# Decoder layer on eight cores: score blocks issued across a set's banks, a narrower window mask, new orders on four engines

## The chip, the cores and the metric

The kernel runs on the eight NeuronCores of one Trainium2 chip. Each core works on its own eight batch rows with its own copy of the weights; the cores don't talk to each other. The metric is device time in microseconds of the slowest core. The engines of a core run independently and meet at semaphores: TensorE (PE: matrix products into PSUM, which has eight banks), VectorE (DVE), ScalarE (ACT), GpSimd (POOL) and SyncE (SP, which here only starts transfers).

## The reference, cut to what matters

x is (64, 128, 128), the context (64, 77, 128); 16 heads of width 8. Three blocks follow each other:

```python
x = x + self_attention(layernorm(x))     # each query sees itself and the 63 keys before it
x = x + cross_attention(layernorm(x), ctx, mask * -100)   # 77 keys, biases on q, k, v, out
z = layernorm(x); zp = z shifted by one token
x = x + sigmoid((mu_r * z + (1 - mu_r) * zp) @ W_r) * (square(relu((mu_k * z + (1 - mu_k) * zp) @ W_k)) @ W_v)
```

Both attentions are softmax attentions over all 16 heads; the layer norms have no scale and no shift.

## The kernel before, in words

A core's eight batch rows are four pairs (p = 0 to 3, b = 0, 1 within the pair). A unit is (s, p) with s = 0 for self and 1 for cross attention. The 16 heads are split over r = 0 to 3: the four heads of group r have their 32 channels at partitions 32r to 32r + 31, and PE uses them as a tile of 32 rows of its array (`tile_position=(32 * r, ...)`).

**Scores are made twice.** A max bank `("M", s, p, b, r, n)` has queries as partitions; DVE reduces it to negative maxima (`take_max`). After eight of them (`split_max`, then PE's `turn_max`, then DVE's `take_maxT`) the unit's `shift` is ready. An exp bank `("E", ...)` has keys as partitions; ACT exponentiates it (`exp`), and PE's `attend` multiplies it with the values. `turn_sums`, `normalize`, `turn_att`, `take_attT`, `project_o` and `add_x1` or `add_x2` end the unit.

**Self scores go in blocks.** Because of the window only a band of keys counts. A bank is made in four blocks a of 32 partitions, each in its own column tile (`BLOCK * a`), so a self bank uses four 32 x 32 tiles of the array that share their rows. A max bank has, per block, a bf16 mask product (L305, 384 columns) and an fp32 score product (L327) of 128, 256, 384 and 384 columns for a = 0 to 3. An exp bank has a mask product (L357, 512 columns), a score product (L368) of 384, 384, 256 and 128 columns, and a bf16 shift product (L390). An fp32 product shows as two records, two passes. Cross banks aren't cut: one mask (L316), one score product (L337, L378), one shift (L395), each 128 or 77 columns of the array wide.

**PE's order is written out by hand**: calls such as `scores(...)`, `attend(...)`, `turn_x(...)`, each naming its bank. A call of `scores` (a set, of two or four banks) runs three steps over its banks: masks, score products, shift products. Within a step it finishes one bank, with its four blocks, before the next. `take` waits until the bank's last reader is done.

**The head.** POOL writes constants (`make_ident`, with the 512-column `ones`), the two window masks (`make_window`; window 0 has 32 x 4 x 128 values, one piece for each block), `max_parts`, and the roots of the layer norms (`root_of`); it zeroes `v_heads` (`pad_v`: one memset of 128 x 1024 and two small ones each) and splits k and q by heads (`split_kq`). PE spreads the windows over the partitions (`spread_window`), ACT copies them out. DVE does the layer norm (`stats_of`, `center_of`, `norm_of`), splits the mask into three bf16 parts (`split_mask`, five dependent steps), and splits the first pair's k and q (`split_first`, L1275) ahead of the maxima. DVE, ACT and POOL have written-out orders too; DVE's k-th `take_max` and ACT's k-th `exp` follow PE's order of banks.

Of the kernel before, what the change touches and what calls it, by code (L numbers as in the profile page):

```python
# [54 lines left out]
def decoder_layer(nc, x, ctx, mask, wq, wk, wv, wo, cwq, cbq, cwk, cbk, cwv, cbv, cwo, cbo,  # L55
# [6 lines left out]
    with ExitStack() as stack:  # L62
# [11 lines left out]
        ones = sb("ones", [P, BANK], BF16)  # L74
# [4 lines left out]
        window = [sb("window0", [BLOCK, 4, T], BF16), sb("window1", [BLOCK, 3, BAND], BF16)]  # L79
        window_rows = [sb("window_rows0", [P, 4, T], BF16), sb("window_rows1", [P, 3, BAND], BF16)]  # L80
# [105 lines left out]
        def _(pe):  # L186
# [12 lines left out]

            def keep_warm(n, count):  # L200
                if new(ones_made, 1):
                    pe.wait_ge(ones_made, 1)
                for s, value in taken[n]:
                    if new(s, value):
                        pe.wait_ge(s, value)
                for _ in range(count):
                    nc.tensor.matmul(banks[n][:, :], ones[:, 0:P], ones[:, :], start=True, stop=True)

# [84 lines left out]
            def max_step(s, p, b, r, n, step):  # L293
                key = (s, p, b, r)
                g = slice(32 * r, 32 * r + 32)
                if step == 0:
                    dst = take(("max",) + key, n)
                    if s == SELF:
# [4 lines left out]
                        for a in range(4):  # L303
                            rows, _, _ = query_block(a)
                            nc.tensor.matmul(dst[rows, 0:I * BAND].rearrange("p (i k) -> p i k", i=I),  # L305
                                             ident_rows[g, :],
                                             window_rows[1][g, min(a, 2), :].unsqueeze(1).to_broadcast([32, I, BAND]),
                                             start=True, stop=False, skip_group_check=True,
                                             tile_position=(32 * r, BLOCK * a))
                    else:  # L310
# [5 lines left out]
                        nc.tensor.matmul(dst[:, 0:I * TC], ones[32 * r:32 * r + 3, 0:P],  # L316
                                         mask_rows[32 * r:32 * r + 3, c:c + TC].unsqueeze(1).to_broadcast([3, I, TC]),
                                         start=True, stop=False, skip_group_check=True, tile_position=(32 * r, 0))
                dst = bank_of[("max",) + key]
                if step == 1:  # L320
                    if s == SELF:
                        if new(k_split[p], 1):
                            pe.wait_ge(k_split[p], 1)
                        for a in range(4):
                            rows, lo, hi = query_block(a)
                            k = T * b + BLOCK * (a - 2)
                            last = nc.tensor.matmul(dst[rows, 0:I * BAND].rearrange("p (i k) -> p i k", i=I)[:, :, lo:hi],  # L327
                                                    kq[p][g, 1, T * b + BLOCK * a:T * b + BLOCK * a + BLOCK],
                                                    kq_heads[p][g, :, 0, k + lo:k + hi],
                                                    start=False, stop=True, skip_group_check=True,  # L330
                                                    tile_position=(32 * r, BLOCK * a))
                    else:
# [9 lines left out]
                    taken[n] = ((max_taken, max_no[key]),)  # L342


            def exp_step(s, p, b, r, n, step):
                key = (s, p, b, r)
                g = slice(32 * r, 32 * r + 32)
                if step == 0:
                    dst = take(("exp",) + key, n)
                    if s == SELF:  # L350
# [4 lines left out]
                        for a in range(4):  # L355
                            rows, _, _ = key_block(a)
                            nc.tensor.matmul(dst[rows, :].rearrange("p (i t) -> p i t", i=I), ident_rows[g, :],  # L357
                                             window_rows[0][g, a, :].unsqueeze(1).to_broadcast([32, I, T]),
                                             start=True, stop=False, skip_group_check=True,
                                             tile_position=(32 * r, BLOCK * a))  # L360
                dst = bank_of[("exp",) + key]
                if step == 1:
                    if s == SELF:
                        if new(q_split[p], 1):
                            pe.wait_ge(q_split[p], 1)
                        for a in (3, 2, 1, 0):
                            rows, lo, hi = key_block(a)
                            nc.tensor.matmul(dst[rows, :].rearrange("p (i t) -> p i t", i=I)[:, :, lo:hi],  # L368
# [1199 lines left out]
```

## Time and profile before

| | |
|---|---|
| median of 3 runs | 121.38 us (121.33 to 122.05) |
| the profiled execution | 121.52 us, of which the span of instructions 119.8 us |
| spans of the eight cores | 118.4 to 119.8 us |
| PE busy | 103.6 us (87% of the span), 1,860 matrix products |
| DVE busy | 82.3 us (69%) |
| ACT busy | 61.1 us (51%) |
| POOL busy | 49.1 us (41%) |
| granted PE clock | mean 0.993 to 1.000 on every core |

How to read the rows further below: times are microseconds from the start of the span of one core. "L327" is the line of the kernel that issued the instruction. In a timeline row the first number is the start, the second how long the group lasts, and xN how many instructions it merges; `[0.64 <-issue]` says that the engine had been idle for 0.64 us before it, and what released it. "issue" is a wait for which the profile has no releaser. In a row of groups the numbers behind the bar are the busy time in us, the mean of one instruction in ns, and idle time ahead of it.

### The profile page before, as it was taken

To read this page: it belongs to the slowest core of one execution; us is meant where nothing else is said; L and a number is where in the kernel's file an instruction comes from. 1 tells how busy PE (TensorE), PEld (TensorE's weight loads), DVE (VectorE), ACT (ScalarE), POOL (GpSimd) and SP (SyncE) were. 2 spreads that over 40 slices of the span, in tenths; PEclk is the share of its full clock that TensorE was granted. 3 is DMA by queue.
4 is the path that set the end of the run, shared out by engine and by line. 5 is a ranking of instruction groups with operands and counts; after the bars stand their busy time and mean duration, and the time that the engine had idled before them with its cause. 6 is when DMAs were issued, how large, how long until landed. Compare 5 with 4: busy or idle time off the path is not lost.

```text
span 119.7 us, 5011 instructions; the slowest of 8 cores (118.4 to 119.8 us)
## 1 busy us (share of the span) xinstructions
PE 103.6 (87%) x1860; PEld 67.5 (56%) x1860; DVE 82.3 (69%) x254; ACT 61.1 (51%) x126; POOL 49.1 (41%) x117
## 2 busy tenths in 40 slices
PE   0119988999999997899999899999999999989970
PEld 0008854366556555566776654554457647878860
DVE  2988899999468727732089898798536742888542
ACT  0354160216704464485943548906779779544230
POOL 5798886889600001940074489290000030331200
PEclk9999999999999999999999999999999999999999
DMA  2553003000000000000000000000000000001021
GB/s 66 156 153 77 12 6 91 3 5 0 8 5 5 0 5 3 5 5 5 0 5 0 0 5 0 3 5 0 3 5 0 5 0 0 5 3 44 0 88 44
DMA packets 5378, 2.48 MB, mean 21 GB/s; under 512 B 1144, under 2 KB 5356, under 8 KB 5356
## 3 DMA queue, kind: packets, MB, share of 16 engines
q1 hardware_dynamic: 5212, 2.11, 6.6%
q8 instruction: 15, 0.25, 0.9%
q10 hardware_dynamic: 144, 0.07, 0.2%
q14 instruction: 7, 0.06, 0.1%
HBM read 1.65 MB, written 0.53 MB: 18 GB/s over the span
## 4 chain that ended last, share of the span: by engine, by line
PE 72%; DVE 11%; issue 8%; POOL 5%; ACT 1%; DVEq 1%; POOLq 0%; ACTq 0%
PE bank L435 13%; PE bank L378 7%; PE bank L327 7%; PE bank L368 5%; PE bank L337 4%; PE bank L211 4%; PE bank L234 4%; PE bank L390 4%; PE bank L357 3%; PE bank L469 3%; PE bank L305 3%; PE bank L449 3%; PE bank L316 2%; PE bank L395 2%; DVE xn L1266 2%
## 5 line engine op out<-in xcount | busy, mean ns | idle before, releaser
L1301 DVE TENSOR_REDUCE neg_max<-bank 128x4 f32<-128x384 f32 (+1 forms) x64 | 28.9, 509 | 8.5 <-PE bank L327 5.2
L965 ACT ACTIVATE probs<-bank,mask_cols 77x512 f32<-77x512 f32 x32 | 19.8, 684 | 5.5 <-PE bank L395 5.5
L960 ACT ACTIVATE probs<-bank 128x512 f32<-128x512 f32 x32 | 16.8, 600 | 9.1 <-PE bank L390 9.1
L435 PE MATMUL bank<-probs,v_heads 128*32 128x128 f32 (+1 forms) x512 | 18.4, 277 | 0.3 <-issue 0.3
L435 PEld LDWEIGHTS bank<-probs,v_heads 128*32 128x32 f32 (+1 forms) x512 | 12.7, 109 | 7.3 <-issue 6.9
L828 POOL TENSOR_SCALAR spreads<-moments 128x2 f32<-128x2 f32 x12 | 3.2, 267 | 26.3 <-DVE moments L1250 25.8
L819 POOL TENSOR_SCALAR kq_heads<-kq,head_mask 128x256 f32<-128x256 f32 x16 | 7.4, 481 | 13.4 <-ACT kq L925 13.4
L811 POOL TENSOR_SCALAR ck_heads<-ck,head_mask 128x154 f32<-128x154 f32 x16 | 6.2, 404 | 15.5 <-ACT ck L917 15.4
L368 PE MATMUL bank<-kq_heads,kq 32*32 32x384 f32 (+2 forms) x256 | 12.0, 408 | 0.5 <-issue 0.4
L801 POOL TENSOR_SCALAR kq_heads<-kq,head_mask 128x256 f32<-128x256 f32 x24 | 11.4, 495 | 2.4 <-ACT kq L893 2.4
L327 PE MATMUL bank<-kq_heads,kq 32*32 32x384 f32 (+2 forms) x256 | 11.2, 406 | 0.0
L378 PE MATMUL bank<-kq_heads,ck 32*77 32x512 f32 x64 | 9.8, 614 | 0.5 <-issue 0.4
L975 ACT ACTIVATE raw<-bank 128x512 f32<-128x512 f32 x8 | 4.8, 595 | 10.1 <-PE bank L435 10.0
L1340 DVE RECIPROCAL den_inv<-bank 128x32 f32<-128x32 f32 x8 | 2.9, 357 | 10.0 <-PE bank L449 9.9
L390 PE MATMUL bank<-shift,pair_sel 32*32 32x128 bf16 (+2 forms) x128 | 9.6, 284 | 0.0
L832 POOL TENSOR_TENSOR root<-spreads,neg_half 128x2 f32<-128x2 f32 x12 | 8.6, 721 | 1.8
L1257 DVE TENSOR_SCALAR xc<-x,moments 128x128 f32<-128x128 f32 x24 | 7.8, 368 | 0.7
L1266 DVE TENSOR_SCALAR xn<-xc,root 128x128 f32<-128x128 f32 x24 | 7.1, 352 | 1.6 <-POOL root L832 1.4
L211 PE MATMUL bank<-ident,xn 128*128 128x128 f32 x24 | 5.5, 313 | 3.0 <-DVE xn L1266 2.5
L357 PE MATMUL bank<-window_rows,ident_rows 32*32 32x512 bf16 x128 | 7.2, 382 | 0.0
L337 PE MATMUL bank<-ck_heads,kq 32*128 32x308 f32 x64 | 6.9, 439 | 0.0
L1326 DVE TENSOR_TENSOR shift<-bank,max_mask 128x512 bf16<-128x512 f32 x8 | 5.5, 687 | 2.0 <-PE bank L419 1.9
(117 smaller groups left out, 196.3 us busy)
## 6 DMA issues: line engine op xcount, KB each, us to landing
x<-x SPq DMA_DIRECT2D x4, 128.0 KB, 3.7
y<-x SPq DMA_DIRECT2D x4, 128.0 KB, 1.8
ctx<-ctx SPq DMA_DIRECT2D x4, 77.0 KB
w_raw<-L_attn_Wq ACTq DMA_DIRECT2D x1, 64.0 KB, 2.6
wT<-L_attn_Wk SPq DMA_DIRECT2D x1, 64.0 KB, 2.8
wT<-L_attn_Wv SPq DMA_DIRECT2D x1, 64.0 KB, 3.8
w_raw<-L_xattn_Wq SPq DMA_DIRECT2D x1, 64.0 KB, 3.0
w_raw<-L_xattn_Wk SPq DMA_DIRECT2D x1, 64.0 KB, 3.1
```

The source lines that it names most:

```text
L211: last = nc.tensor.transpose(dst[:, rows * b:rows * b + rows], src[0:rows, b, :], ident[0:rows, 0:rows])
L327: last = nc.tensor.matmul(dst[rows, 0:I * BAND].rearrange("p (i k) -> p i k", i=I)[:, :, lo:hi], kq[p][g, 1, T * b + BLOCK * a:T * b + BLO ...
L337: last = nc.tensor.matmul(dst[:, 0:I * TC], kq[p][g, 1, T * b:T * b + T], ck_heads[p][g, :, TC * b:TC * b + TC], start=False, stop=True, s ...
L357: nc.tensor.matmul(dst[rows, :].rearrange("p (i t) -> p i t", i=I), ident_rows[g, :], window_rows[0][g, a, :].unsqueeze(1).to_broadcast([3 ...
L368: nc.tensor.matmul(dst[rows, :].rearrange("p (i t) -> p i t", i=I)[:, :, lo:hi], kq[p][g, 0, T * b + BLOCK * a:T * b + BLOCK * a + BLOCK], ...
L378: nc.tensor.matmul(dst[0:TC, :], ck[p][g, TC * b:TC * b + TC], kq_heads[p][g, :, 1, T * b:T * b + T], start=True, stop=False, skip_group_c ...
L390: last = nc.tensor.matmul(dst[rows, :].rearrange("p (i t) -> p i t", i=I)[:, :, lo:hi], pair_sel[g, b, 0:BLOCK], shift[g, u, :, lo:hi], st ...
L435: last = nc.tensor.matmul(dst[32 * c:32 * c + 32, T * (2 * b + half):T * (2 * b + half) + T], v_heads[s][p % 2][0:KEYS[s], b, I * r + i, : ...
L801: last = nc.gpsimd.tensor_scalar(kq_heads[p][:, i, side, :], kq[p][:, side, :], head_mask[:, i:i + 1], 1.0, ALU.mult, ALU.mult)
L960: nc.scalar.activation(dst[:, b, r, :], src[:, :], ACT.Exp).then_inc(exp_done, 1)
L965: nc.scalar.activation(dst[0:TC, b, r, :], src[0:TC, :], ACT.Exp, bias=mask_cols[:, c:c + 1])\
L1301: nc.vector.tensor_reduce(neg_max[:, unit_no[s, p], r, b, :], bank_of["max", s, p, b, r][:, 0:I * keys].rearrange("p (i k) -> p i k", i=I) ...
```

## The change

- **Blocks across banks.** `scores` now loops over step, then over four turns, then over the banks. A turn issues one block of every bank. Max banks take the blocks in the order 2, 3, 0, 1; exp banks 0, 1, 2, 3 for masks and score products, and 3, 2, 1, 0 for shift products. `take` isn't called for score banks any more: the wait for each bank's last reader stands in the first turn of the first step, ahead of that bank's first mask product. Cross banks issue all in turn 0, so inside a cross set the instructions and their order stay.
- **Window 0** is one strip of 96 + 128 = 224 columns instead of 4 x 128; block a reads it from column 96 - 32a.
- **`ones`** has 128 instead of 512 columns, and its memset goes behind the third root on POOL. `max_parts` is zeroed before window 0. The unused `keep_warm` is gone. The four small memsets of `xeT` become four tiny ACT copies (`zero_before`) at the start of ACT's order.
- **New orders** on PE, ACT, DVE and POOL. On PE `project_kq(0)` comes ahead of `project_v(0)`. On POOL all four `pad_v` come in a row after `root_of(0, 2)` and `make_ones`, and `root_of(0, 3)` after the splits of pair 2. On DVE `stats_of(0, 2)` stands ahead of `norm_of(0, 0)`, `take_v(0)` ahead of the maxima, and `center_of(0, 3)` and `norm_of(0, 3)` come much later. PE's self sets: 6 max pairs, 6 exp pairs, 5 max fours, 5 exp fours (before: 5, 3, 5, 6, and one mixed four of two max and two exp banks). Cross sets: 2 max pairs, 2 exp pairs, 7 and 7 fours in both. SP's order is the same.

The core of the diff, most of the written-out orders left out:

```diff
-            def max_step(s, p, b, r, n, step):
+            def max_step(s, p, b, r, step, turn_no):
...
+                dst = bank_of[("max",) + key]
+                if s == SELF:
+                    a = (2, 3, 0, 1)[turn_no]
+                    rows, lo, hi = query_block(a)
...
-                        for a in range(4):
-                            rows, lo, hi = query_block(a)
...
+                if step == 1 and turn_no == (3 if s == SELF else 0):
                     last.then_inc(max_made, 1)
...
+            def exp_step(s, p, b, r, step, turn_no):
...
+                if s == SELF:
+                    a = turn_no if step < 2 else 3 - turn_no
+                    rows, lo, hi = key_block(a)
...
+                        q = BAND - BLOCK * a
+                        nc.tensor.matmul(heads, ident_rows[g, :],
+                                         window_rows[0][g, q:q + T].unsqueeze(1).to_broadcast([32, I, T]),
...
             def scores(*tiles):
+                for what, s, p, b, r, n in tiles:
+                    bank_of["max" if what == "M" else "exp", s, p, b, r] = banks[n]
                 for step in range(3):
-                    for what, s, p, b, r, n in tiles:
-                        if what == "M":
-                            max_step(s, p, b, r, n, step)
-                        else:
-                            exp_step(s, p, b, r, n, step)
+                    for turn_no in range(4):
+                        for what, s, p, b, r, n in tiles:
+                            if step == 0 and turn_no == 0:
+                                for sem_read, value in taken[n]:
+                                    if new(sem_read, value):
+                                        pe.wait_ge(sem_read, value)
+                            if what == "M":
+                                max_step(s, p, b, r, step, turn_no)
+                            else:
+                                exp_step(s, p, b, r, step, turn_no)
...
-            project_v(0, 5)
-            project_kq(0, 6)
-            project_v(1, 7)
-            project_kq(1, 0)
...
+            project_kq(0, 5)
+            turn_x(0, 2, 6)
+            project_kq(1, 7)
+            project_v(0, 0)
+            project_kq(2, 1)
+            turn_mask(2)
+            project_v(1, 3)
+            scores(("M", 0, 0, 1, 2, 4), ("M", 0, 0, 0, 0, 5), ("M", 0, 0, 1, 3, 6), ("M", 0, 0, 0, 1, 7))
...
+            scores(("E", 1, 0, 0, 2, 1), ("E", 1, 0, 0, 3, 5))
+            scores(("E", 1, 0, 1, 0, 3), ("E", 1, 0, 1, 2, 0), ("E", 1, 0, 1, 1, 2), ("E", 1, 0, 1, 3, 4))
+            turn_max(1, 1, 6)
+            turn_ctx(2, 1)
+            attend(1, 0, 0, 0, 7)
             attend(1, 0, 0, 1, 7)
+            scores(("E", 1, 1, 0, 2, 5), ("E", 1, 1, 1, 0, 3), ("E", 1, 1, 0, 3, 1), ("E", 1, 1, 1, 1, 6))
...
             make_ident()
             make_window(1)
+            zero_max_parts()
             make_window(0)
-            zero_max_parts()
             root_of(0, 0)
             root_of(0, 1)
+            root_of(0, 2)
+            make_ones()
             pad_v(SELF, 0)
-            root_of(0, 2)
-            root_of(0, 3)
-            zero_before(0)
             pad_v(SELF, 1)
             pad_v(CROSS, 0)
+            pad_v(CROSS, 1)
             split_kq(1, 0)
```

## Rows read from the trace of the kernel before

**Rows 1.** Stretch, busy PE, PEld, DVE, ACT, POOL, then PEclk, DMA, GB/s

```profile
31.42:60.89 29.47, 27.84 (x787) 17.90 (x787) 14.87 (x39) 16.86 (x35) 5.47 (x15) 1.00 0.01 4
```

**Rows 2.** PE's timeline: masks of a four-bank max set; work after it

```profile
43.70 0.38 PE L305 MATMUL bank<-window_rows,ident_rows 32*32 32x384 bf16 x16
...
44.93 0.64 PE L435 MATMUL bank<-probs,v_heads 128*32 128x128 f32 x16
```

**Rows 3.** L327's records in flight (x) in stretches of that set

```profile
43.85:43.90 0.05, 0.03 (x8) 1.00 0.00 0
43.90:43.95 0.05, 0.05 (x8) 1.00 0.00 0
...
44.15:44.20 0.05, 0.05 (x20) 1.00 0.00 0
```

**Rows 4.** PE's groups by shape: widest products of the max sets

```profile
L327 PE MATMUL bank<-kq_heads,kq 32*32 32x384 f32 x128 | 11.2, 487 | 0.0
```

**Rows 5.** PE's timeline: two four-bank exp sets, what follows each

```profile
48.49 0.43 PE L357 MATMUL bank<-window_rows,ident_rows 32*32 32x512 bf16 x16
...
49.75 0.77 PE L357 MATMUL bank<-window_rows,ident_rows 32*32 32x512 bf16 x16
...
57.53 0.43 PE L357 MATMUL bank<-window_rows,ident_rows 32*32 32x512 bf16 x16
...
58.98 0.66 PE L449 MATMUL bank<-ident,raw 128*128 128x128 f32 x4
```

**Rows 6.** PE's timeline: max pair, exp pair, mixed set, what follows each

```profile
23.00 0.36 PE L305 MATMUL bank<-window_rows,ident_rows 32*32 32x384 bf16 x8
...
23.93 0.70 PE L246 MATMUL bank<-xT,wT 128*128 128x256 f32 x2
...
36.84 0.49 PE L357 MATMUL bank<-window_rows,ident_rows 32*32 32x512 bf16 x8
...
38.07 0.66 PE L449 MATMUL bank<-ident,raw 128*128 128x128 f32 x4
38.65 0.39 PE L357 MATMUL bank<-window_rows,ident_rows 32*32 32x512 bf16 x4
...
39.81 0.77 PE L357 MATMUL bank<-window_rows,ident_rows 32*32 32x512 bf16 x16
```

**Rows 7.** POOL in the head: groups by shape, and one timeline row

```profile
L774 POOL TENSOR_SCALAR_AFFINE_SELECT window<-window 32x512 bf16<-32x512 bf16 x2 | 1.3, 670 | 0.4 <-POOL window L759 0.2 <-POOL window L774 0.2
...
L746 POOL MEMSET ones<- 128x512 bf16 x1 | 0.5, 524 | 0.4 <-POOLq L1554 0.4
...
12.83 0.95 POOL L784 MEMSET v_heads<- 128x1024 f32 x1
```

**Rows 8.** PE's timeline: project_v(0), then project_kq(0)

```profile
10.99 1.06 PE L234 MATMUL bank<-wT,xT 128*128 128x128 f32 x4
11.84 0.95 PE L246 MATMUL bank<-xT,wT 128*128 128x256 f32 x2
```

**Rows 9.** DVE's timeline: cast of split_mask, split_first, first maxima, first shift

```profile
12.75 1.08 DVE L1205 CAST mask_parts<-mask_r 8x77 bf16<-8x77 f32 x1
...
14.52 3.88 DVE L1275 TENSOR_SCALAR kq_heads<-kq,head_mask 128x256 f32<-128x256 f32 x8
...
18.92 1.94 DVE L1301 TENSOR_REDUCE neg_max<-bank 128x4 f32<-128x384 f32 x4
...
25.30 0.69 DVE L1326 TENSOR_TENSOR shift<-bank,max_mask 128x512 bf16<-128x512 f32 x1
```

**Rows 10.** ACT's costliest group: the cross exponentials

```profile
L965 ACT ACTIVATE probs<-bank,mask_cols 77x512 f32<-77x512 f32 x32 | 19.8, 683 | 5.4 <-PE bank L395 5.4
```

**Rows 11.** Timeline of the tail: turn_x(2, 3), then DVE's last addition

```profile
112.32 0.41 PE L211 MATMUL bank<-ident,xn 128*128 128x128 f32 x2 [0.17 <-issue]
...
117.16 0.42 DVE L1386 TENSOR_TENSOR x<-gate,x 128x256 f32<-128x256 f32 x1
```

**Rows 12.** PE's timeline: products after a gap without a releaser

```profile
41.72 0.55 PE L368 MATMUL bank<-kq_heads,kq 32*32 32x256 f32 x7 [0.64 <-issue]
```

More of the change, by code:

```diff
@@ L197, in take @@
                 return banks[n]
[L200 to L207, printed above, removed]
             def turn(dst, src, rows, tile=P):
@@ L315, in max_step @@
                         c = TC * (PAIR * p + b)
-                        nc.tensor.matmul(dst[:, 0:I * TC], ones[32 * r:32 * r + 3, 0:P],
+                        nc.tensor.matmul(dst[:, 0:I * TC], ones[32 * r:32 * r + 3, :],
                                          mask_rows[32 * r:32 * r + 3, c:c + TC].unsqueeze(1).to_broadcast([3, I, TC]),
                                          start=True, stop=False, skip_group_check=True, tile_position=(32 * r, 0))
[L319 to L324, printed above, removed]
-                            rows, lo, hi = query_block(a)
[L326 to L332, printed above, removed]
+                    if step == 1:
                         if new(cq_ready, p + 1):
@@ new lines, in _ @@
+            turn_sums(0, 1, 6)
+            project_cv(1, 5)
+            attend(0, 2, 0, 0, 7)
+            attend(0, 2, 0, 1, 7)
+            scores(("M", 0, 3, 1, 0, 4), ("M", 0, 3, 1, 2, 2), ("M", 0, 3, 1, 1, 6), ("M", 0, 3, 1, 3, 5))
+            attend(0, 2, 1, 0, 7)
+            attend(0, 2, 1, 1, 7)
+            turn_att(0, 1, 3)
+            turn_x(1, 0, 0)
+            project_v(3, 1)
+            turn_sums(0, 2, 4)
+            project_cq(0, 2)
+            turn_max(0, 3, 6)
+            project_o(0, 1, 7)
@@ new lines, in _ @@
+            attend(1, 2, 1, 1, 5)
+            attend(1, 2, 1, 0, 5)
+            scores(("E", 1, 3, 0, 0, 4), ("E", 1, 3, 0, 2, 0), ("E", 1, 3, 0, 1, 1), ("E", 1, 3, 0, 3, 7))
+            turn_sums(1, 2, 6)
+            turn_x(2, 0, 5)
+            attend(1, 3, 1, 0, 3)
+            attend(1, 3, 1, 1, 3)
+            mix_key(0, 2)
+            turn_att(1, 2, 4)
+            attend(1, 3, 0, 0, 3)
+            attend(1, 3, 0, 1, 3)
+            project_o(1, 2, 6)
+            turn_x(2, 1, 5)
+            mix_value(0, 0)
@@ L708, in _ @@
+            turn_sums(1, 3, 1)
+            mix_key(1, 7)
+            mix_gate(0, 4)
+            turn_att(1, 3, 2)
+            mix_gate(1, 3)
+            project_o(1, 3, 6)
+            turn_x(2, 2, 5)
+            mix_value(1, 1)
+            mix_key(2, 7)
+            mix_gate(2, 4)
+            turn_x(2, 3, 2)
+            mix_value(2, 0)
+            mix_key(3, 3)
+            mix_gate(3, 6)
             mix_value(3, 5)
@@ L789, in pad_v @@
                                      [:, :, j, 2 * DH + j:2 * DH + j + 1], 1.0).then_inc(v_ones, 1)
-            def zero_before(_):
-                for p in range(NP):
-                    nc.gpsimd.memset(xeT[p][:, :, 0:1], 0.0).then_inc(xe_zero, 1)
             def split_kq(p, side):
@@ L888, in load_weights, with zero_before @@
                 nc.scalar.dma_start(w_raw[:, 7, :], wq).then_inc(wqk_in, 16)
+            def zero_before(_):
+                if new(neg_half_made, 1):
+                    act.wait_ge(neg_half_made, 1)
+                for p in range(NP):
+                    nc.scalar.activation(xeT[p][:, :, 0:1], neg_half[:, :].unsqueeze(2), ACT.Copy, scale=0.0)\
+                        .then_inc(xe_zero, 1)
             def copy_out(dst, src, made, count, ready):
@@ L1534, in _ @@
             stats_of(2, 3)
-            square_key(1)
+            gate_y(1)
             center_of(2, 3)
+            norm_of(2, 3)
             square_key(2)
-            norm_of(2, 3)
-            gate_y(1)
             gate_y(2)
```

668 lines of the change are left out of this document (316 added, 352 removed).

## The prediction, made before the changed kernel was run

> **What bounds the kernel now.** I read the busy time by stage first. In the stage that holds nearly all score and value work of the self attention, TensorE (PE) is busy 27.84 of 29.47 us [rows 1]; the cross stage (61 to 99 us) looks the same in that view, and the chain of waits runs mostly through PE. VectorE (DVE) is busy about half of that stage, so there a microsecond of PE is nearly a microsecond of the end. The head (0 to 26 us) differs: DVE and GpSimd (POOL) set the pace. The tail is a chain PE, ScalarE (ACT), DVE for the last pair. Then I read PE's timeline set by set (a set is one call of `scores`), and the head's timelines on POOL and DVE. PE's granted clock is 1.00 (the 2.4 GHz level) in all stages but the last, before and, by the same density of work, after.
>
> **What a self set costs now.** A max set of four banks is 16 masks (L305) and 16 fp32 products, each recorded as two passes (32 records of L327). It takes 44.93 - 43.70 = 1.23 us to the next work [rows 2]. Only 8 of its L327 records run in the first 50 ns, and the stretch after that adds none; 20 are in flight only 0.3 us later [rows 3]. The 8 are the first passes of two banks, all four blocks; the other two banks enter behind. A pass of 384 columns is recorded at 487 ns [rows 4], one of 128 at about 272 (same view), so about 107 ns per 128 columns: 0.32 us a pass, 0.64 us for a wide block's two. The number in flight still rises at 44.20, 0.33 us after the first product (43.87), when the last wide block enters. So the set streams for 0.33 + 0.64 = 0.97 us, where a set whose wide blocks go first would need about 0.73: the wide ones start at once (0.64), and the blocks entering last have 256 columns (0.30 + 2 x 0.21 = 0.73).
>
> **Part 1, block by block.** The new loop issues block a of all banks, then the next block, with the wide blocks first (2, 3, 0, 1 for max, 0 to 3 for exp). For a four-bank max set: -0.23 us. For a four-bank exp set the widest block is mask + 0.64 + shift product; the last one now enters 0.30 us late, afterwards it doesn't: -0.30 us where the set stands alone (58.98 - 57.53 = 1.45 now), but less where the next set already overlaps it (49.75 - 48.49 = 1.26 now) [rows 5]. There are 5 four-bank max sets before and after; 6 four-bank exp sets before and 5 after. Sum: 5 x 0.23 + 5 x 0.30 = 2.65 us. Lower bound: exp sets that overlap gain 0.1 each and one max set lies in the head under DVE, 4 x 0.23 + 5 x 0.1 = 1.4. Two-bank sets fit wholly into the first group of entries and gain nothing; they cost 0.93 (max) and 1.23 us (exp) [rows 6], so more per bank.
>
> The new order has more of these: the mixed set (1.16 us [rows 6]) becomes a max and an exp pair (0.93 + 1.23: +1.0), and one exp four becomes two pairs (2.46 - 1.45 = +1.0 at most). Pairs on different row groups may overlap, as the mixed set shows by holding four banks in 1.16, so I take +1.4 for both of 0.5 to 2.0. Net of part 1: -2.65 + 1.4 = **-1.2 us**, from -2.1 to +0.6.
>
> The waits ahead of each bank's first mask are the same semaphores that `take` waited on. What is new behind a late bank are blocks 1 to 3 of the earlier banks' masks: 12 masks, 3 ns apart in the trace, so nothing unless a bank is late; then the whole set is late, which it was before too, since products follow masks.
>
> A rule of the Trainium skill (TensorE: Matmul & The Clock Gate, Part 3, The mechanism) says that a weight load overlaps running matmuls only when the row group differs. By it the old order, four blocks of one row group in a row, would pay its loads in the open, and the new one would gain far more; its own time is with the rivals. The trace speaks against it: the first 8 records above come from only two row groups and start within 50 ns.
>
> **Part 2, the head.** POOL loses the memset of `ones` in front (0.52 us [rows 7]; it moves, at 128 columns, behind the third root), and window 0 shrinks from 512 to 224 columns: its two selects go from 670 ns [rows 7] to below the 432 ns of window 1's 288-wide ones in the same view, its memset from 0.51 to about 0.3. Sum: 0.52 + 2 x 0.24 + 0.2 = 1.2 us earlier for root(0, 0). max_parts before window 0 is the same sum, and window 0 isn't needed until the exp sets. DVE now does stats(0, 2) before norm(0, 0) (+0.7), so that norm starts about 0.9 us earlier, as does PE's turn_x(0, 0). `project_v(0)` leaves the place before `project_kq(0)`: 11.84 - 10.99 = 0.85 us [rows 8]. So kq(0) is ready about 1.75 us earlier, at some 12.2 us.
>
> It can't be used at once. A v_heads memset of POOL (0.95 us) holds up DVE's cast: 1.08 us, ending with the memset, where the steps around it take about 0.2 [rows 7, 9]. The new POOL order puts all four memsets in a row, from about 9.1 to 13.9 us, just where DVE must do norm(0, 2), the five steps of split_mask and split_first. Before, split_first came free of them only at 15.4 and ended 18.40 [rows 9]. Now I expect it from 13.9, eight steps at 0.42, to about 17.3: -1.1. take_v(0) is now ahead of the first max (+0.42) and center(0, 3) is not (-0.55), so the first max comes at about 17.7, 1.2 us before 18.92. To the end of the first shift DVE then has 10 maxes (0.49), v(1), split and shift as before, but no norm(0, 3) and v(0) (-0.9): 24.0 instead of 25.99 [rows 9]. Against this, at the first exp set PE has done 14 max banks instead of 18 (4 banks, 1.3 us), and DVE owes norm and center of pair 3 (1.1). Net head: **-0.9 us**; bounds 0 (the memsets shut DVE out through to 15.4 again) and -2.0 (they don't at all).
>
> The Trainium skill (SBUF — State Buffer, Summary: rules for kernel authors) says that when DVE is in its two-port mode or has two SBUF inputs, the second of DVE and GpSimd to issue fully blocks. The trace agrees (1.08 us against 0.2).
>
> ACT's zero_before (4 tiny copies) brings its table load forward into idle time, where nothing waited on ACT: nothing. The four small xeT memsets that leave POOL were hidden.
>
> **Part 3, the orders.** Cross sets keep their inner order (no blocks). But the new order lets exp sets of cross pairs 0 and 1 follow each other, with only value products between. Four cross exponentials take ACT 4 x 0.683 = 2.7 us [rows 10]; a cross exp set (1.24 us from start to the next work in PE's timeline) and two value products (about 0.55 each in the timeline) feed them in 2.3. Three such sets in a row leave PE some 1.2 us short, of which other pieces (turns, projections) cover half: **+0.4 us** (0 to 3). In the tail, the last pair's mix_gate(2) no longer lies between turn_x(2, 3) and mix_key(3), and gate_y(2) leaves the path of square_key(3). From 112.32 to 117.58 it is now 5.3 us [rows 11]; summed from its parts (turn 0.41, copy 0.39, key 0.9, relu 0.39, square 0.43, value 0.68, gate 0.42, add 0.42, some 0.1 between each) it is 4.8: **-0.5 us**.
>
> PE once stands still 0.64 us with no releaser, in the middle of products [rows 12], in a stretch dense with instructions. The profile's instruction queue moves 15 packets of some 16 KB in the span, and PE has 2 x 1,860 records, about 250 a packet; so I read the gap as code arriving late. The number of instructions stays, so it is 0 in the sum, but faster sets may run dry more often (+1).
>
> **Sum.** -1.2 - 0.9 + 0.4 - 0.5 = -2.2 us. The profiled execution took 121.52 us (span 119.8), close to the median of 121.38 us. So 121.38 - 2.2 = 119.2 us.
>
> **Rivals.**
> (a) The gain is larger: sets gain the full 2.65 and pairs overlap (-2.1), DVE isn't blocked (-2.0), tail -0.5, and ACT keeps up: -4.6, 116.8 us. For it: different row groups do overlap. Against: the memset row.
> (b) Nothing much comes: self sets overlap already, as the 1.26 us set shows, and the pairs cost what fours gain (part 1 at 0), head -0.5 under the memsets, tail -0.5, ACT +0.4: 120.8 us, and up to 122.
> (c) Slower: ACT becomes the bound in the cross stage. If each of the nine cross exp sets has to wait for ACT's 2.7 us instead of PE's 2.3, that is +3.6, and three of them with one value product between instead of two add 3 x 0.55: +5.2 in place of +0.4, 121.38 - 2.6 + 5.2 = 124.0. It makes the kernel slower from 2.6 us of such waits on. Against: ACT is idle for about a third of the cross stage now, while PE isn't.
> (d) The row-group case: the old order exposes its weight loads of about 0.1 us (each of L327's records); if only one in four blocks of the 11 fours hid badly, 11 x 4 x 0.1 = 4.4 more: 114.8 us.
> That rule is the Trainium skill's, cited above; the 50 ns row is against it.
>
> **Chances.** Forecast (118.2 to 120.2) 0.45, (a) 0.19, (b) 0.23, (c) 0.11, (d) 0.02. A measurement here tells 1% from no change, so faster (under 120.2) 0.66, within 1% 0.22 (most of (b)), slower 0.12. The range 116.6 to 121.9 leaves out (c), (d) and the ends of (a) and (b), about 0.18.
>
> **What would show it.** Part 1: a four-bank max set lasting about 1.0 us and an exp set about 1.15, with 8 records in the first 50 ns again. Head: the first max at 17.7, the first exp set near 24.4, and DVE steps of about 1 us beside each v_heads memset. Orders: waits of PE on exponentials (L965) after 75 us; the tail from turn_x(2, 3) at 4.8. I'm wrong if four-bank sets keep 1.23 and 1.45, if the pairs of different banks don't overlap, or if PE's busy share in the cross stage falls below nine tenths.

## The result, and the profile after: slower, and in every run the clock of at least one core fell

| | before | after |
|---|---|---|
| median | 121.72 us in the runs beside it (121.33 to 122.38) | 131.14 us (130.2 to 131.4, 4 runs) |
| ratio | | 1.075, 95% interval 1.066 to 1.085 |
| spans by core, profiled run | 118.4 to 119.8 us | seven cores 120.3 to 122.3 us, core 1 129.9 us |
| PE clock, that run | 0.993 to 1.000 | seven cores 0.994 to 1.000, core 1 0.921 |

The forecast was 119.2 us. Two things happened. In every run at least one core had a mean granted clock of 0.92 to 0.93 and ended about 8 us late: core 1 (129.9 us), in two others core 4 (129.6) and core 2 (128.7), and in the fourth cores 0, 1 and 3 together. It isn't one bad core. And the cores that kept their clock averaged 121.1 us, 2.0 us more than before (119.1). The ratios here and below leave out slow runs, in which one die ends over 1% after the other at a lower clock or which lie over 1.5% above the kernel's fastest; the fourth run is one.

The cores of the profiled run, and then busy time by stretch on core 1 and on core 6, which kept its clock (columns as in [rows 1]):

```profile
core 1: 129.9 us, clock 0.921
...
core 6: 121.8 us, clock 1.000
```

```profile
14.00:20.00 6.00, 3.94 (x78) 2.28 (x84) 5.69 (x16) 0.90 (x2) 5.56 (x13) 1.00 0.07 17
20.00:22.00 2.00, 2.00 (x56) 1.10 (x45) 2.00 (x6) 0.38 (x1) 0.49 (x2) 1.00 0.39 101
22.00:39.00 17.00, 17.00 (x289) 9.88 (x278) 8.67 (x24) 5.42 (x11) 5.76 (x14) 0.50 0.01 2
39.00:60.00 21.00, 21.00 (x598) 14.16 (x602) 10.84 (x29) 10.97 (x22) 4.67 (x10) 0.92 0.02 4
...
14.00:20.00 6.00, 5.25 (x92) 3.26 (x90) 5.76 (x16) 1.50 (x3) 5.18 (x13) 1.00 0.10 27
...
22.00:39.00 17.00, 16.65 (x490) 10.60 (x486) 12.99 (x33) 7.52 (x16) 8.07 (x20) 1.00 0.02 4
```

Core 1 ran at the lower level (1.2 GHz, 0.50) from 22 to 39 us and did 289 products there, where core 6 did 490. The mean of 0.92 in the next row says that the low level lasted some 3 us longer (0.08 x 21 / 0.5). PE's busy column shows nothing of it: 17.00 of 17. The clock fell some 2 us after a stretch in which PE had been busy only 3.94 of 6 us. PE's timeline shows what lay there, core 1 first, then core 6:

```profile
11.80 0.38 PE L237 MATMUL bank<-xT,wT 128*128 128x256 f32 x1
...
15.30 0.38 PE L297 MATMUL bank<-window_rows,ident_rows 32*32 32x384 bf16 x16
17.00 0.88 PE L305 MATMUL bank<-kq_heads,kq 32*32 32x384 f32 x32 [1.31 <-DVE kq_heads L1290]
...
19.26 0.32 PE L201 MATMUL bank<-ident,ctx 77*128 77x77 f32 x2 [0.74 <-DVE v_heads L1305]
```

```profile
13.77 0.38 PE L237 MATMUL bank<-xT,wT 128*128 128x256 f32 x1
...
16.19 0.38 PE L297 MATMUL bank<-window_rows,ident_rows 32*32 32x384 bf16 x16
16.50 0.88 PE L305 MATMUL bank<-kq_heads,kq 32*32 32x384 f32 x32
...
18.77 0.33 PE L201 MATMUL bank<-ident,ctx 77*128 77x77 f32 x2 [0.75 <-DVE v_heads L1305]
```

The cores start alike, but a product of `project_kq` drops from 0.63 to 0.38 us at a different moment on each: near 11.8 us on core 1, near 13.8 on core 6 (the granted clock reads 1.00 on both sides, so only the durations tell). Core 1 came to the first max products early and waited 1.31 us for DVE's `split_first`, and 0.74 us more later for its `take_v`. Core 6 had the second wait alone and kept its clock. What held DVE up is in its own and POOL's timeline of core 1:

```profile
11.72 1.15 DVE L1209 TENSOR_SCALAR mask_f<-mask_in 8x77 f32<-8x77 int32 x1
12.97 1.06 DVE L1213 CAST mask_parts<-mask_f 8x77 bf16<-8x77 f32 x1
...
14.94 3.85 DVE L1290 TENSOR_SCALAR kq_heads<-kq,head_mask 128x256 f32<-128x256 f32 x8
```

```profile
11.87 0.95 POOL L794 MEMSET v_heads<- 128x1024 f32 x1
...
13.03 0.95 POOL L794 MEMSET v_heads<- 128x1024 f32 x1
```

Each DVE step of about 0.2 us beside a memset takes over 1 us and ends with the memset, the mechanism of [rows 7, 9].

**The self sets** on core 0, which kept its clock (answering to [rows 2, 5, 6]), and L305's records in flight in a set that starts its products at 32.56, with the shapes of the first of them (answering to [rows 3]):

```profile
24.21 0.35 PE L297 MATMUL bank<-window_rows,ident_rows 32*32 32x384 bf16 x8
...
30.80 0.65 PE L432 MATMUL bank<-probs,v_heads 128*32 128x128 f32 x16
...
32.38 0.38 PE L297 MATMUL bank<-window_rows,ident_rows 32*32 32x384 bf16 x16
32.56 0.91 PE L305 MATMUL bank<-kq_heads,kq 32*32 32x384 f32 x32
33.40 0.70 PE L236 MATMUL bank<-xT,wT 128*128 128x256 f32 x2
...
35.47 0.43 PE L348 MATMUL bank<-window_rows,ident_rows 32*32 32x512 bf16 x16
...
36.79 0.80 PE L348 MATMUL bank<-window_rows,ident_rows 32*32 32x512 bf16 x16
```

```profile
32.55:32.60 0.05, 0.04 (x8) 1.00 0.00 0
32.60:32.65 0.05, 0.05 (x8) 1.00 0.00 0
32.90:32.95 0.05, 0.05 (x28) 1.00 0.00 0
```

```profile
L305 PE MATMUL bank<-kq_heads,kq 32*32 32x384 f32 x8 | 0.5, 481 | 0.0
```

A max four takes 33.40 - 32.38 = 1.02 us in place of 1.23; 8 records again enter in the first 50 ns, now all of them 384 columns wide (before, 4 of 8), and 28 are in flight 0.35 us later, where before it were 20 after 0.3 us and 23 after 0.35. An exp four takes 36.79 - 35.47 = 1.32 us, no better than 1.26. From 24.21 to 30.80 lie two max pairs, four exp pairs and a max four: 6.59 us.

**The stages behind** don't show in busy shares but in what PE waited for, from 60 us on (columns: us in total, times, longest), before on core 6 and after on core 0:

```profile
PE bank L211 <- DVE att L1343: 0.8, 2, 0.5
...
PE bank L234 <- DVE k_act L1370: 0.4, 1, 0.4
```

```profile
PE bank L201 <- DVE xn L1281: 0.8, 1, 0.8
PE bank L374 <- DVE shift L1341: 0.7, 2, 0.5
PE bank L374 <- ACT probs L979: 0.7, 1, 0.7
PE bank L201 <- DVE att L1358: 0.5, 1, 0.5
PE bank L416 <- DVE max_parts L1331: 0.3, 1, 0.3
PE bank L477 <- ACT xeT L907: 0.3, 1, 0.3
PE bank L224 <- DVE k_act L1385: 0.3, 1, 0.3
```

From the single gaps (with one of 0.2 us that isn't shown), PE waited 3.8 us for DVE and ACT there, 1.3 us before: 2.5 us more. In return its gaps without a releaser [rows 12] are fewer over the whole span from 25 us on: 0.2 us on core 0 and 0.5 at most, where before they sum to 0.9 (core 6) to 1.8 us.

### The profile page after: what moved, and what is told of

Its sections match the earlier page's. It is cut to its first block, busy times and chain, and to the rows that moved or that the text cites. A ratio compares the mean times of both kernels' runs of the same rounds, so it can differ in the third digit from the quotient of the medians.

```text
span 129.9 us, 5012 instructions; the slowest of 8 cores (120.3 to 129.9 us)
## 1 busy us (share of the span) xinstructions
PE 111.9 (86%) x1860; PEld 74.3 (57%) x1860; DVE 83.6 (64%) x254; ACT 61.4 (47%) x130; POOL 47.6 (37%) x113
## 4 chain that ended last, share of the span: by engine, by line
PE 64%; DVE 21%; issue 9%; ACT 1%; DVEq 1%; POOLq 1%; POOL 1%; ACTq 0%
PE bank L432 12%; PE bank L305 7%; PE bank L355 6%; PE bank L374 6%; PE bank L348 4%; PE bank L201 4%; PE bank L297 3%; DVE neg_max L1316 3%; PE bank L325 3%; PE bank L365 3%; DVE stats L1261 3%; PE bank L466 2%; PE bank L224 2%; PE bank L446 2%; DVE xn L1281 2%
## 5 line engine op out<-in xcount | busy, mean ns | idle before, releaser
L974 ACT ACTIVATE probs<-bank 128x512 f32<-128x512 f32 x32 | 16.8, 606 | 11.8 <-PE bank L365 11.8
L432 PEld LDWEIGHTS bank<-probs,v_heads 128*32 128x32 f32 (+1 forms) x512 | 13.3, 112 | 6.2 <-issue 5.8
L807 POOL TENSOR_SCALAR kq_heads<-kq,head_mask 128x256 f32<-128x256 f32 x24 | 11.3, 490 | 13.3 <-ACT kq L907 13.2
L305 PE MATMUL bank<-kq_heads,kq 32*32 32x384 f32 (+2 forms) x256 | 14.3, 524 | 1.3 <-DVE kq_heads L1290 1.3
L355 PE MATMUL bank<-kq_heads,kq 32*32 32x384 f32 (+2 forms) x256 | 14.3, 475 | 0.0
L825 POOL TENSOR_SCALAR kq_heads<-kq,head_mask 128x256 f32<-128x256 f32 x16 | 7.3, 478 | 11.9 <-ACT kq L939 11.8
L365 PE MATMUL bank<-shift,pair_sel 32*32 32x384 bf16 (+2 forms) x128 | 10.4, 324 | 0.0
L348 PE MATMUL bank<-window_rows,ident_rows 32*32 32x512 bf16 x128 | 9.4, 440 | 0.0
L297 PE MATMUL bank<-window_rows,ident_rows 32*32 32x384 bf16 x128 | 7.3, 411 | 0.0
L355 PEld LDWEIGHTS bank<-kq_heads,kq 32*32 32x32 f32 x256 | 6.2, 114 | 1.5 <-issue 1.0
L1261 DVE BATCH_NORM_STATS2 stats<-x 128x6 f32<-128x128 f32 x24 | 6.3, 333 | 0.9 <-DVE x L1366 0.5
```

The source lines that it names most:

```text
L297: nc.tensor.matmul(heads, ident_rows[g, :], window_rows[1][g, min(a, 2), :].unsqueeze(1).to_broadcast([32, I, BAND]), start=True, stop=Fal ...
L305: last = nc.tensor.matmul(heads[:, :, lo:hi], kq[p][g, 1, T * b + BLOCK * a:T * b + BLOCK * a + BLOCK], kq_heads[p][g, :, 0, k + lo:k + hi ...
L348: nc.tensor.matmul(heads, ident_rows[g, :], window_rows[0][g, q:q + T].unsqueeze(1).to_broadcast([32, I, T]), start=True, stop=False, skip ...
L355: nc.tensor.matmul(heads[:, :, lo:hi], kq[p][g, 0, T * b + BLOCK * a:T * b + BLOCK * a + BLOCK], kq_heads[p][g, :, 1, T * b + lo:T * b + h ...
L365: last = nc.tensor.matmul(heads[:, :, lo:hi], pair_sel[g, b, 0:BLOCK], shift[g, u, :, lo:hi], start=False, stop=True, skip_group_check=Tru ...
L432: last = nc.tensor.matmul(dst[32 * c:32 * c + 32, T * (2 * b + half):T * (2 * b + half) + T], v_heads[s][p % 2][0:KEYS[s], b, I * r + i, : ...
```

## Experiments

"Mean core" below is the mean span of all eight cores over the compared runs of a kernel; it is finer than the slowest core's. It stands against the kernel before in the same job.

### What makes the clock fall

**The loop alone and the orders alone.** e1 is the kernel before with only the new `max_step`, `exp_step` and `scores`; e2 is the changed kernel with only the old ones.

```diff
 # e2_banks_with_after, against the changed kernel
-                    for turn_no in range(4):
-                        for what, s, p, b, r, n in tiles:
+                    for what, s, p, b, r, n in tiles:
+                        # max_step, exp_step: all four blocks of a bank, as before
```

> The kernel before, with the new block-by-block loop alone (old orders, old head). Theory A (the new orders, with their idle time in the head, bring the clock of one core down): no core falls, and 5 max fours at -0.2 us plus exp fours at -0.1 to -0.3 us give 119.5 to 120.5 us. Theory B (the block-by-block issue itself brings the clock down): one core of the eight shows a mean granted clock near 0.92 in each run and a span of about 128 us, 130 us in all.

> The changed kernel with the old bank-by-bank loop (orders, head and window as changed). Theory A: one core still falls to a mean clock near 0.92, 131 to 133 us. Theory B: no core falls; the undisturbed cores' 120.3 us plus 4 max fours at 0.2 us, 121 to 122.5 us span.

e1: 1.007 (1.003 to 1.011), no core below 0.984 in ten runs: the loop doesn't bring the clock down. e1's time misses both theories: 119.5 to 120.5 us was expected, and it took 122.8 beside 122.1 for the kernel before. e2: 135.5 us median, and in each of six runs three to five cores fell, to 0.89 to 0.91 (one to 0.95). So the fall comes with what e2 keeps: the orders, with the head's edits and the narrow window. Theory B is out. Why more cores fall with the old loop than with the new one (one to three) stays open.

**PE kept busy in the gaps.** e3 is the changed kernel with products that nobody reads, ahead of the first max set and of `project_v(2)`:

```diff
+            fill(4, 10)    # 10 bf16 products, 128x128x288, into a bank that is free
             scores(("M", 0, 0, 1, 2, 4), ("M", 0, 0, 0, 0, 5), ("M", 0, 0, 1, 3, 6), ("M", 0, 0, 0, 1, 7))
+            fill(2, 10)
             project_v(2, 1)
```

> The changed kernel with 2 x 10 extra bf16 products of 128 rows x 128 columns x 288 on TensorE, whose results nobody reads, ahead of the first max set and of project_v(2), where TensorE had stood idle for 1.31 and 0.74 us on the core that fell. If idle time of TensorE in the head is what lets the clock fall: no core below 0.99, spans about 121 us, 122 us in all. If the cause lies elsewhere (score work, total power): one core still at 0.92, 131 us or more.

PE by stretch on core 1 of e3:

```profile
14.00:20.00 6.00, 6.00 (x80) 4.47 (x79) 4.20 (x15) 1.20 (x2) 4.45 (x11) 1.00 0.07 16
...
22.00:39.00 17.00, 16.98 (x481) 11.07 (x476) 13.98 (x35) 7.26 (x15) 6.81 (x17) 1.00 0.02 4
```

No clock below 0.993 in four runs, 125.7 us (ratio 1.032, 1.027 to 1.036): 5.4 us faster than the changed kernel with 20 products more. The filling itself costs more than expected (122 us): the cores end at 122.3 to 124.2 us.

**The gap brought into the kernel before.** e7 delays DVE, e9 delays it as much but gives PE unread products for the wait ahead of the first max set:

```diff
 # e7_idle_before, on DVE
+            for half in range(2):
+                nc.vector.memset(spare[:, half, :], 0.0)     # 128 x 1024 f32 each
             split_first(0)
 # e9_idle_filled, on PE besides
             turn_mask(0)
+            fill(1, 12)
             scores(("M", 0, 0, 0, 0, 1), ("M", 0, 0, 0, 1, 2))
```

> The kernel before with two extra DVE memsets of 128x1024 f32 (nobody reads them) ahead of split_first, so that TensorE, already warm, waits some 2 us longer for the first max products. If that idle time is what lets the clock fall: one or several cores show a clock near 0.9 and the kernel takes 130 us or more. If the fall belongs to the new orders' instruction mix: no core falls and the delay costs its own 2 us, 123.5 us.

> The kernel before with the same two extra DVE memsets ahead of split_first as in e7_idle_before, and 12 extra bf16 products of 128x128x288 on TensorE (nobody reads them) ahead of the first max set, in the time that it would have waited. If idle TensorE lets the clock fall: no core below 0.98 and about 123.5 us, 5 us faster than e7_idle_before although it does more work. If the delay itself (later DVE work, other phases between the engines) does it: cores at 0.93 to 0.97 and 128 us, as in e7.

PE on core 3 of e7, and on core 2 of e9:

```profile
14.00:20.00 6.00, 3.31 (x48) 1.85 (x46) 5.84 (x13) 1.83 (x6) 5.57 (x11) 0.89 0.11 24
20.00:30.00 10.00, 9.66 (x119) 3.94 (x115) 7.37 (x20) 0.98 (x2) 4.20 (x10) 0.50 0.06 16
```

```profile
14.00:20.00 6.00, 4.65 (x62) 3.08 (x60) 5.84 (x13) 1.83 (x6) 5.53 (x12) 1.00 0.09 22
20.00:30.00 10.00, 9.47 (x232) 5.07 (x232) 9.79 (x26) 1.58 (x3) 6.48 (x15) 1.00 0.07 19
```

e7: 128.85 us (1.060, 1.053 to 1.067), a little under the 130 us expected. In the profiled run seven of the eight cores fell, six to 0.966 to 0.973 and one to 0.933; the eighth, which kept 0.999, had come late to the fast products, with idle times of 0.51, 0.67 and 0.96 us where the others had three of together 3.0 to 3.3 us. e9: 124.9 us (1.025, 1.013 to 1.036), no clock below 0.99 in either of its two runs, 4 us faster than e7 with twelve products more. The old orders and the old loop fall as well once PE idles; the delay alone doesn't do it. With e3 this shows the cause: idle time of PE in the head. How much of it is needed isn't shown: e9's cores still idle 0.5 to 1.9 us between 14 and 22 us and keep their clock, where e7's fallen cores have 3.0 to 3.3 and core 1 of the changed kernel 2.05.

**Taking the gap away at its root.** e5 is the changed kernel with the two cross memsets of POOL behind the splits of pair 1:

```diff
             pad_v(SELF, 1)
-            pad_v(CROSS, 0)
-            pad_v(CROSS, 1)
             split_kq(1, 0)
             split_kq(1, 1)
+            pad_v(CROSS, 0)
             split_kq(2, 0)
+            pad_v(CROSS, 1)
             split_ck(0)
```

> The changed kernel with one edit on POOL: the two v_heads memsets of the cross attention (0.95 us each, 11.87 to 14.0) go behind the splits of pair 1. In the changed kernel DVE's mask steps took 1.15 and 1.06 us beside such memsets, so split_first came at 14.94 and TensorE, warm early on core 1, stood idle 1.31 us for it. If DVE's lateness is what makes the idle time, and idle time what lets the clock fall: split_first about 2 us earlier, no core below 0.99, and 119 to 121 us. If the fall has another cause: one core at 0.92 and 130 us.

DVE on core 0:

```profile
12.05 0.27 DVE L1209 TENSOR_SCALAR mask_f<-mask_in 8x77 f32<-8x77 int32 x1
12.42 0.19 DVE L1213 CAST mask_parts<-mask_f 8x77 bf16<-8x77 f32 x1
...
13.66 2.19 DVE L1290 TENSOR_SCALAR kq_heads<-kq,head_mask 128x256 f32<-128x256 f32 x8
```

`split_first` starts at 13.66, not 14.94, and its eight steps take 2.19, not 3.85 us, since POOL's own splits begin only at 15.28 (14.69 on core 1 of the changed kernel). The gaps between 14 and 21 us are gone on all cores. In four of ten runs no core fell: 122.4 us in place of 131.1 (1.006 of before, 1.001 to 1.010), so two moved lines are worth 8.7 us there. In the six others one core still stood at 0.97 and ended some 2 us late; the median of all ten is 124.0 us, some 7 us below the changed kernel. That misses the expected 119 to 121 us with no clock below 0.99. In e12 below, core 3 shows the smaller fall after a gap of 0.66 us near 23 us:

```profile
22.00:24.00 2.00, 1.34 (x27) 0.65 (x27) 1.83 (x4) 0.56 (x2) 1.88 (x6) 0.96 0.00 0
24.00:26.00 2.00, 2.00 (x43) 1.22 (x44) 1.67 (x4) 0.39 (x1) 2.00 (x6) 0.50 0.03 8
```

The gap alone doesn't decide it: all eight cores of that run have one there, of 0.31 to 0.81 us, and only two fell. What else it takes stays open.

### What the block-by-block loop is worth

e6 is e5 with the old loop. e8 is e1 with blocks only for sets of max banks. e10 is the kernel before with head edits and two memsets moved (further below); e11 adds the loop for max sets to it, e13 the whole loop:

```diff
 # e8_max_blocks and e11_head_max_blocks
+                blocks = all(what == "M" for what, *_ in tiles)
                 for step in range(3):
+                    for first in (range(4) if blocks else tiles):
+                        for second in (tiles if blocks else range(4)):
```

> The same, with the old bank-by-bank loop in place of the block-by-block one. Compared with e5_pads_later it prices the loop under the new orders: by the prediction's terms it is 1.4 to 2.6 us slower than e5; by the run of the loop alone (0.8 us slower than the kernel before) it is up to 1 us faster.

> The kernel before with the block-by-block loop only for sets that hold nothing but max banks; exp sets and the mixed set stay bank by bank (key blocks 3 to 0 as before). If the exp fours are what lost time in the run of the whole loop: 0.3 to 0.9 us faster than before (the max fours' 0.2 us each). If the gain of the max fours is given back by waits and by instruction fetch: 121.5 to 122.5 us, no change.

> The same as e10_old_orders_head, with the block-by-block loop for sets of max banks only. If the 0.2 us of each max four reaches the end once DVE isn't held up in the head: 0.4 to 0.8 us below e10. If the gain is given back behind it (waits on DVE, instruction gaps): within 0.3 us of e10, or above it as e8_max_blocks was above before.

> e10_old_orders_head with the whole block-by-block loop, max and exp sets (the loop of the changed kernel). If the loop gains by itself and lost only by the memset beside cbv_wide: 0.3 to 1.2 us below e10, 119.2 to 120.1 us, by the set durations (ten sets from 32 us on: 15.51 us before, 14.76 with the loop). If the exp blocks lose: 0.3 us or more above e10.

| with the loop | without | ratios to before | mean core, difference |
|---|---|---|---|
| e1, all sets | before | 1.007 and 1 | +0.50 us |
| e8, max sets | before | 1.004 and 1 | +0.25 us |
| e5, all, new orders | e6 | 1.006 and 1.011 | -0.27 us |
| e11, max, on e10 | e10 | 0.987 and 0.988 | -0.04 us |
| e13, all, on e10 | e10 | 0.997 and 0.988 | +0.62 us |

The forecast for this part had been -2.65 us before the pairs; nothing like it shows, and e6 isn't the 1.4 to 2.6 us slower than e5 that was expected by the prediction's terms. The row of e5 is of the four runs without a fallen core; over all runs e5 (124.0 us) is slower than e6 (122.6, four runs, no core below 0.986), and whether the loop bears on those falls wasn't tested. The sets of e1 and of before stand in the same order, so they can be compared one by one (medians of eight cores). From 32 us on ten self sets take 15.5 us before and 14.8 in e1: two max fours 1.23 (the first up to 1.39 on half of the cores) to 1.02, a third 1.23 to 1.40 (its masks now wait for banks), an exp pair 1.22 to 1.13, the mixed set 1.16 to 1.27, and the exp fours 2.32 to 1.86, 1.26 to 1.32, 2.81 to 2.58, 1.60 to 1.73 and 1.45 to 1.43. So 0.75 us is gained there. But e1 enters this stretch 1.2 us later. Before it PE is paced by DVE's maxima, so a shorter set brings nothing, and then a memset of POOL meets DVE's copy of `cbv_wide`. e1, core 7, DVE and PE:

```profile
30.48 1.32 DVE L1186 COPY cbv_wide<-cols 128x128 f32<-128x128 f32 x1
```

```profile
32.05 0.46 PE L554 MATMUL bank<-wT,cbv_wide 128*128 128x128 f32 x2 [0.91 <-DVE cbv_wide L1186]
```

and POOL's row beside it, then the same copy in the kernel before (core 6), which ends ahead of the memset:

```profile
30.77 0.95 POOL L789 MEMSET v_heads<- 128x1024 f32 x1
```

```profile
29.83 0.43 DVE L1181 COPY cbv_wide<-cols 128x128 f32<-128x128 f32 x1
```

All cores of e1 wait 0.6 to 1.0 us more for DVE in the self stage than before. Where this doesn't happen (e11 against e10, no such wait in either), the max blocks are worth nothing that can be measured. With the exp blocks (e13) PE's gaps without a releaser grow in the self stage, 0.87 us a core on average against 0.56 in e10, 2.05 us on core 7, the slowest (120.0 us). That would be half of the 0.62 us, by one profiled run of each; the other half stays open.

### What the head and the orders are worth

e4 is the kernel before with the head's order edits; e14 has two memsets moved and nothing else; e10 has both; e12 is e5 with each cross exponential on 128 instead of 512 columns, so it leaves out three quarters of that softmax's exponentials and its output isn't the reference's; it ran once.

```diff
 # e14_memsets_only (and e10)
-            pad_v(SELF, 1)
-            pad_v(CROSS, 0)
             split_kq(1, 0)
+            pad_v(SELF, 1)
             split_kq(1, 1)
+            pad_v(CROSS, 0)
 # e4_head_alone (and e10)
-            project_v(0, 5)
             project_kq(0, 6)
+            project_v(0, 5)
```

> The kernel before with the head's order edits alone (kq ahead of v in pairs 0 and 1, memset of ones moved back, max_parts ahead of window 0, stats(0, 2) ahead of norm(0, 0), split_mask behind norm(0, 2)). By the prediction's head term: 0.3 to 0.9 us faster, 120.5 to 121.1 us. If the head's timing lets the clock fall: one core at 0.92 and 130 us.

> The kernel before with nothing changed but the place of two v_heads memsets on POOL, behind the splits of k (pair 1) and of q (pair 1). If they are the larger part of what e10 gained: 0.7 to 1.2 us below before. If the gain of e10 is mostly the head edits' (0.7 us in e4): 0 to 0.5 us below before. The clock stays above 0.98 on all cores in either case.

> The kernel before (its orders, its bank-by-bank loop) with the head edits of e4_head_alone, and the two v_heads memsets of POOL that collided with DVE moved behind the splits of pair 1. If the memsets hold DVE up as the trace reads: split_first from about 13.6 and 2.2 to 3 us long, 0.5 to 1.5 us below e4_head_alone, 119.9 to 120.9 us beside 121.5 for before. If DVE just waits elsewhere: 121 us. Against e6_pads_banks (122.6) it prices the new orders behind the head: 1.5 to 2.5 us if the waits on DVE and ScalarE in the cross stage and the tail are what they cost.

> e5_pads_later with each cross exponential of ScalarE on 128 instead of 512 columns (part of the softmax left out, so the output isn't the reference's). If ScalarE bounds the cross stage of the changed kernel: the 0.67 us wait of TensorE on probs goes and the kernel gains more than 1 us, 121 us. If VectorE is the partner that is late there: the 0.67 us goes or turns into a wait on DVE, the 1.2 us of waits on DVE stay, and the gain is below 0.7 us, 121.4 to 122.1 us.

e4: 0.994 (0.991 to 0.997), mean core -0.67 us. e14: 0.998 (0.995 to 1.000), -0.58 us, between its two expectations. e10: **0.988 (0.981 to 0.995), 120.4 us, -1.47 us**, somewhat more than the two together; the fastest kernel of this study, level with e11 (0.987, 0.978 to 0.995). DVE on core 0 of e10:

```profile
13.14 2.19 DVE L1275 TENSOR_SCALAR kq_heads<-kq,head_mask 128x256 f32<-128x256 f32 x8 [0.25 <-ACT kq L893]
...
17.52 1.95 DVE L1301 TENSOR_REDUCE neg_max<-bank 128x4 f32<-128x384 f32 x4
```

The first max comes at 17.52 [rows 9: 18.92], and PE's gaps between 14 and 22 us sum to 0.16 us on seven cores and 0.41 on one: the head is faster and no clock falls.

e6 against e10 prices the new orders without any fall: 1.011 against 0.988, 2.8 us (both have the old loop and moved memsets; e6 also has the narrow window). The profiles of the two account for most of it: from 60 to 118 us PE waits 3.8 us for DVE and ACT in e6 and 1.3 in e10, as in the changed kernel and the one before.

e12: undisturbed cores 119.5 to 120.5 us, as in e5 (119.3 to 120.5). The wait on `probs` disappeared, and PE's waits on DVE in the cross stage rose from 1.24 to 1.9 us. Giving ACT a quarter of the columns gains nothing: DVE is the late partner, ACT only stands in front of it.

## Why the prediction was wrong

1. **The clock (the step that failed most, some 7 us).** "PE's granted clock is 1.00 ... before and, by the same density of work, after." It was read off the stages before and carried over. The prediction then worked out that PE would be ready earlier and DVE held up by four memsets in a row, that is, an idle time of PE in the head, and priced it only by its own length. No rival had it, so the range couldn't hold the result. In the three runs with one fallen core it ended at 128.7 to 129.9 us, the slowest of the others at 121.8 to 122.6. A time lies some 1.5 us above the span of its slowest core, so by an estimate from these spans the kernel would have taken 123 to 124 us without the fall: still outside the range (up to 121.9), and slower, not faster. Items 3 to 8 are about that part.
2. **The memsets.** The mechanism was right: DVE steps of about 1 us beside each (1.15 and 1.06). Taken as a cost of DVE alone, it was bounded by "the memsets shut DVE out"; what it did through PE's idle time was not thought of.
3. **The head, -0.9.** On core 0 the first shift ended at 24.7 (predicted 24.0; 25.99 on [rows 9]'s core), the first max came at 18.1 (17.7). The term was about right where the clock held: the same kind of edits alone gave -0.7 (e4). That it was near rests partly on luck: the prediction had the memsets hold DVE up, but not POOL's own splits, which begin earlier where PE is early. On core 1 they stood beside all eight steps of `split_first`, and the first max came at 19.1, later than the 18.92 before.
4. **Block order, max sets, -0.23 each.** Right in size, 1.23 to 1.02, and so was the picture of the wide blocks entering first. Wrong was to count it toward the end: rows of PE at 27.84 of 29.47 us busy [rows 1] don't say that a microsecond of PE is one of the end. Banks, DVE and instruction gaps took it back (e8, e11).
5. **Block order, exp sets, -0.30.** Failed. 1.45 became 1.43, 1.26 became 1.32, 1.60 became 1.73. The two that gained, 2.32 to 1.86 and 2.81 to 2.58, are those in which some cores have a gap without a releaser. Rival (b), in part, is what the loop did. **The pairs, +1.4**, overlap as the prediction took it: at 0.93, 1.23 and 1.02 us each the seven sets from 24.21 to 30.80 would take 7.80 us, and they take 6.59.
6. **Rival (d)**, different row groups hiding their weight loads, is out: the records entering first are as many as before, and no set shrank by such a step.
7. **Cross orders, +0.4 (up to 3).** Undersized. With the tail's it is 2.5 us of waits. Rival (c) had the sign and the stage but the wrong engine: ACT's share was 0.67 us, and e12 shows DVE behind it. PE's busy share in the cross stage didn't give it away: 35.53 of 38 us on core 0, 36.96 before, above the nine tenths that the prediction had named as its sign.
8. **The tail, -0.5.** From turn_x(2, 3) to the last addition it is 118.25 - 113.11 = 5.14 us, 5.26 before [rows 11]: -0.1. And PE now waits 0.80 us for DVE's `xn` ahead of it:

```profile
113.11 0.41 PE L201 MATMUL bank<-ident,xn 128*128 128x128 f32 x2 [0.80 <-DVE xn L1281]
...
117.83 0.42 DVE L1401 TENSOR_TENSOR x<-gate,x 128x256 f32<-128x256 f32 x1
```

## What to carry to other kernels

An idle time of PE costs more than its length when PE's clock follows its work: before moving a step that makes PE early or its partner late, look for the gap on every core and in several runs, since the products become fast at different moments on the cores and which one falls changes. The busy share doesn't show a fallen clock; the granted clock and the number of instructions in a stretch do. Look on POOL for a memset beside each DVE step that PE waits for: moving it cost nothing here, and was worth 7 to 9 us where the clock hung on it (e5) and 0.6 us of a mean core where it didn't (e14).

## What the runs showed of the hardware

- PE at the lower level (0.50, 1.2 GHz) for 17 us while busy 17.00 of 17 us, mostly with 32 x 32 products, and some 3 us later back at 1.00, without having idled. Idle times of 1.31 and 0.74 us stood before it. The Trainium skill (TensorE: Matmul & The Clock Gate, Part 1) says that a hardware block sets the array's clock by how busy PE has been recently; the trace agrees for the fall (e3, e7, e9), and shows besides that a PE that never idles can stay low for some 20 us in such products.
- Which core falls changes from run to run. In e2 the first fast product lay at 12.3 to 12.9 us on the five cores that fell, with 1.5 to 2.0 us of idle time between 14 and 20 us, and at 13.2 to 14.1 us on the three that kept their clock, with 0.3 to 1.0. But in the kernel before core 3 had 1.7 us of it, spread over gaps at 14.8 and 17.8 us, and kept its clock. What the spacing does stays open.
- DVE is slowed without a memset too: `split_first` took 0.27 us a step nearly alone (2.19 / 8, e5) and 0.48 beside POOL's splits (3.85 / 8), which take 0.49 each themselves (5.34 / 11). The Trainium skill (SBUF — State Buffer, Summary: rules for kernel authors) says that of DVE in its two-port mode, or with two SBUF inputs while the GpSimd operation reads SBUF, and GpSimd the second to issue blocks until the first has finished; steps of DVE as long as POOL's agree with that. Of the two conditions the one on reading can't be what holds DVE beside a memset, which reads nothing.
- Gaps of PE without a releaser differ from core to core in one run: in e13, 0.26 us in the self stage of core 0 and 2.05 on core 7, running the same program, with spans of 117.2 and 120.0 us.
